# Final layer norm of a graph layer with experts: the closing add on GpSimd, gamma read from a PSUM bank

## The diff under test

VectorE no longer adds `G`: its product increments a new semaphore, and GpSimd, after its last indirect store, waits for that and adds `G` in place for each late group, then increments the semaphore on which ScalarE's store waits. Before the late groups VectorE copies gamma once to the first 256 columns of a PSUM bank (`turn`, last used by the expert steps' transposes), and the late products read it there. The early groups are unchanged.

```diff
@@ gpsimd
                 pool.indirect_dma_start(moe_out[:, :], bass.IndirectOffsetOnAxis(ap=xs[s % XR][:, D:D + 1].bitcast(I32), axis=0),
                                         ys[u], None).then_inc(y_out[u], 16)
+
+            for g, (i, n) in enumerate(FGS):
+                u, r = g % FR, (LASTR if i == W - 1 else P)
+                pool.wait_ge(mix_weighed, g + 1)
+                pool.tensor_tensor(o_t[u][0:r, 0:n, :], o_t[u][0:r, 0:n, :], G[0:r, i:i + n, :], ALU.add).then_inc(out_ready, 1)
@@ vector
-                dve.tensor_tensor(o_t[u][0:r, 0:n, :], z_t[g % 2][0:r, 0:n, :], over(gamma_sb[0:r, :], 0, [[0, n], [1, D]]), ALU.mult)
-
-            def mix_add(g):
-                i, n = FGS[g]
-                u, r = g % FR, (LASTR if i == W - 1 else P)
-                dve.drain()
-                dve.tensor_tensor(o_t[u][0:r, 0:n, :], o_t[u][0:r, 0:n, :], G[0:r, i:i + n, :], ALU.add).then_inc(out_ready, 1)
-
+                dve.tensor_tensor(o_t[u][0:r, 0:n, :], z_t[g % 2][0:r, 0:n, :], over(gamma_row[0:r, :], 0, [[0, n], [1, D]]), ALU.mult).then_inc(mix_weighed, 1)
+
+            gamma_row = turn[:, 0:D]
+            dve.wait_ge(xs_kept, STEPS)
+            dve.tensor_copy(gamma_row, gamma_sb)
             for g in range(len(FGS)):
                 mix_measure(g)
                 if g > 0:
                     mix_times(g - 1)
                 mix_scale(g)
-                if g > 0:
-                    mix_add(g - 1)
             mix_times(len(FGS) - 1)
-            mix_add(len(FGS) - 1)
```

More of the change, by code:

```diff
@@ L478, in build @@
         out_ready = sem("out_ready")
+        mix_weighed = sem("mix_weighed")
         stored = sems("stored", FR)
```

## The computation

```python
x = x + _L0_gnn_ref(_layernorm(x), src, dst, edge_weight, W, bias)   # two hops of a sparse sum
h = _layernorm(x)
y = h + moe(h)                       # two of 16 experts per node, weighted
mu, var = mean(y, -1), variance(y, -1)
x = x + (y - mu) / sqrt(var + EPS) * gamma + beta
```

## Baseline

| | |
|---|---|
| time, median of 3 runs | 2982.89 us (2975.61 to 2986.1) |
| profiled execution | 2983.04 us, its span 2981.2 us |
| TensorE busy | 2730.3 us, 92% |
| VectorE busy | 1296.6 us, 43% |
| ScalarE busy | 394.6 us, 13% |
| GpSimd busy | 1775.0 us, 60% |

### Its profile

The page is one execution under the profiler, slowest core; times in us unless marked ns, Lnnn a source line. Parts: engine busy times, 40 slices in busy tenths (PEclk is TensorE's granted clock), DMA queues, the critical chain, the costliest instruction groups (busy, mean ns, idle before and its releaser), DMA issues.

```text
span 2981.2 us, 35992 instructions
## 1 busy us (share of the span) xinstructions
PE 2730.3 (92%) x10988; PEld 1908.2 (64%) x10988; DVE 1296.6 (43%) x3101; ACT 394.6 (13%) x1028; POOL 1775.0 (60%) x1835
## 2 busy tenths in 40 slices
PE   3899687789999999899999999999999997999995
PEld 1468555556666666465655555544588886999994
DVE  6567534544455455434334443310154433343565
ACT  2510000000000000000000000000054332333442
POOL 5777777777777777777777777774023222332330
PEclk9999898899999999999999999999999997999997
DMA  9788656555655655556666554322376547888894
GB/s 288 151 276 294 224 179 199 175 176 166 205 195 179 210 184 189 193 169 192 182 195 183 172 155 134 93 80 87 121 229 179 162 145 209 255 247 248 289 304 158
DMA packets 487052, 571.85 MB, mean 192 GB/s; under 512 B 92503, under 2 KB 391133, under 8 KB 486574
## 3 DMA queue, kind: packets, MB, share of 16 engines
q1 hardware_dynamic: 233618, 367.07, 40.0%
q10 hardware_dynamic: 191148, 173.81, 18.1%
q0 software_dynamic: 62096, 28.66, 3.8%
HBM read 372.95 MB, written 200.56 MB: 192 GB/s over the span
## 4 chain that ended last, share of the span: by engine, by line
PE 87%; issue 5%; DVE 3%; DMA 2%; ACTq 1%; SPq 1%; DVEq 1%; POOL 0%; ACT 0%; POOLq 0%
PE row L1455 35%; PE row L1458 18%; PE col L1468 9%; PE col L1481 8%; PE row L1561 6%; PE col L1570 6%; PE row L1418 2%; PE eq L1552 1%; ACTq L766 1%; DMA adj<-zeros 1%; PE row L1510 1%; POOL slot_in L741 0%; DVE room L1140 0%; PE col L1592 0%; PE col L1411 0%
## 5 line engine op out<-in xcount | busy, mean ns | idle before, releaser
L731 POOL DMA_INDIRECT adj<-tot_all,idx_all x1612 | 1544.4, 958 | 512.1 <-issue 490.7
L1455 PE MATMUL row<-room 128*128 128x512 f32 x2352 | 1053.4, 609 | 109.6 <-issue 109.0
L1455 PEld LDWEIGHTS row<-room 128*128 128x128 f32 x2352 | 458.2, 196 | 679.7 <-issue 677.7
L1458 PE MATMUL row<-room 128*128 128x256 f32 x2450 | 539.8, 380 | 4.7 <-DMA room<-adj 4.7
L1458 PEld LDWEIGHTS row<-room 128*128 128x128 f32 x2450 | 467.5, 191 | 90.2 <-issue 28.5
L1140 DVE TENSOR_TENSOR room<-row,room 128x256 f32<-128x256 f32 x49 | 20.8, 424 | 962.0 <-PE row L1458 962.0
L747 POOL DMA_INDIRECT moe_out<-room x113 | 133.8, 1184 | 304.8 <-DVE room L1334 300.3
L741 POOL DMA_INDIRECT slot_in<-room,pos_t x98 | 95.4, 973 | 328.8 <-DVE pos_t L1241 306.2
L1481 PE MATMUL col<-room 128*128 128x256 f32 x1254 | 284.7, 384 | 0.7 <-DVE room L1140 0.7
L1468 PE MATMUL col<-room 128*128 128x256 f32 x1196 | 266.8, 381 | 15.8 <-DVE room L1140 15.8
L1150 DVE TENSOR_TENSOR G<-col,G 128x512 f32<-128x512 f32 x234 | 161.5, 690 | 271.0 <-PE col L1481 137.7
(11 more groups left out here) (194 smaller groups left out, 1602.7 us busy)
## 6 DMA issues: line engine op xcount, KB each, us to landing
room<-adj SPq DMA_DIRECT2D x422, 448.0 KB, 3.8
adj<-zeros ACTq DMA_DIRECT2D x45, 3136.0 KB, 14.0
room<-in_L_ffn_w SPq DMA_DIRECT2D x110, 512.0 KB, 5.0
adj<-tot_all,idx_all POOLq DMA_INDIRECT x1612
room<-adj SPq DMA_DIRECT2D x159, 128.0 KB, 2.3
room<-adj SPq DMA_DIRECT2D x45, 384.0 KB, 3.3
room<-slot_in SPq DMA_DIRECT2D x113, 129.0 KB, 4.1
room<-in_L_ffn_b SPq DMA_DIRECT2D x113, 128.0 KB, 4.6
```

The source lines that it names most:

```text
L731: pool.indirect_dma_start(adj[:, :], bass.IndirectOffsetOnAxis(ap=idx_all[:, col:col + 1], axis=0), tot_all[:, col:col + 1], None).then_in ...
L1455: last = pe.matmul(row_bank[w % 2][:, :].rearrange("p (h d) -> p h d", h=2), block_, yz(s), start=(s == 0), stop=(s == W - 1))
L1458: last = pe.matmul(row_bank[w % 2][:, D:2 * D], block_, yz(s)[:, 1, :], start=(s == 0), stop=(s == W - 1))
```

## Timing with the edit

Run time went up by 0.7%.

The changed kernel takes 3003.08 us (median of 5 runs, 3001.02 to 3006.72), the kernel before 2983.01 us (5 runs, 2975.61 to 2986.1). The ratio is 1.007, with a 95% interval from 1.0059 to 1.0082: slower by 20 us, where 2982.5 us had been forecast. The profiled execution took 3002.67 us, its span is 3000.9 us, 19.7 us over the span before.

A forecast was written before the change was run, and what follows sets the result against it. The prediction took the chain of VectorE, ScalarE and TensorE over the last 45 us as the only stake. Its terms, -1.2 + 0.7 + 0.2 = -0.3 us, gave 2982.5 us, range 2977 to 2989.

The forecast's parts named there:

- Everything before the late groups keeps its order: The change acts only on the last 45 us of a 2981 us span; everything earlier, GpSimd's scatters included, is unaffected.
- The last add stays on the path: End of chain: last add, now on GpSimd, about 1.4 us in place of 0.69, plus 0.2 us for the hop.
- The final store: End of the program: the last store takes 2.9 us from issue to landing, as before the change.
- The add of 1.76 us in the chain: Late groups: taking the add at 2970.00 off VectorE gains 1.2 us, not 1.76; the next product waits for ScalarE's normalisations.
- The other side: Late groups: GpSimd adds at four to five times VectorE's time queue up, ScalarE blocks; about 2994 us, chance 0.05.

## Review

### Why the prediction was wrong

The measured outcome, 3003.08 us against 2983.01 us, is the sum of three costs of giving the adds to GpSimd, none of which had a term in the forecast of 2982.5 us: slower indirect stores, 9.0 us, a VectorE that is held beside the adds, 7.5 us, and a drain of GpSimd that is no longer hidden, 7.0 us. What the moved adds gain is under the scatter of the runs. The three costs come from later runs, in which the whole change cost 23.0 us (3005.03 against 2982.03) and not 20.1; that difference is open.

**Everything before the late groups keeps its order, so only the end of the chain is at stake.** This step failed first and cost most. The order was kept, the durations were not. With a tensor add in GpSimd's program its 1612 indirect stores into the adjacency matrix take 967 ns each and not 958, from 23 us on. The kernel before with a single add of 128x1 elements on GpSimd after all its stores, and nothing else, took 2990.46 us against 2981.48: 9.0 us. By itself 1612 times 9 ns is 14.5 us of GpSimd's time; TensorE's row sums, which read the matrix, came to their last large matmul 8.1 us later in the mean of four profiles with a tensor add on GpSimd than of four without, so the rest is hidden. What makes the store slower inside GpSimd is open. That the add is there at all, and not its run, is what matters, since the stores run before it; a further iota in the same place, a kind that GpSimd's program already has, left 958 ns and 2980.35 us.

**The last add stays on the path, at twice VectorE's time and a hop; the rest of the adds on GpSimd costs nothing.** The size was near: 1.26 us for the last add against an estimate of 1.4, 3.42 us against 1.76 for the large ones, a ratio of 1.8 to 1.9. The hop from the end of the last product to the start of the add was 0.08 us against an estimate of 0.2. What the step left out is that the two engines exclude each other. GpSimd's add reads two tensors from SBUF, and a VectorE instruction with two inputs in SBUF stands still until the add has ended: the square of six numbers per partition took 3.35 us in place of 0.17. The changed kernel with those vectors in PSUM took 2997.48 us against 3005.03: 7.5 us. The Trainium skill, SBUF — State Buffer, section "Who interferes with whom", says: "A DVE instruction with two SBUF inputs contends with a GpSimd instruction that reads SBUF". The trace agrees: 3.35 us beside the add, and 0.17 us beside it with one input in PSUM. The change itself had moved gamma to PSUM, for the product. In the changed kernel no product ran beside an add (the one before the first large add ends at 2967.96, the add runs from 2968.03 to 2971.45, and the next product starts at 2975.36), so no run shows that this spared anything. It left the small vectors in SBUF, which come right behind the product and so beside the add.

**The final store, 2.9 us from issue to landing, is the same.** The store was, it was issued at 2991.34 and had landed by 2993.6. The end was not: the program closes when the slowest engine has drained, and GpSimd's drain ends 9.3 us after its last instruction. Before, that instruction was a store at 2920.36, 57 us ahead of the end of VectorE's last add, and the drain was hidden; after, it is the last add itself, and the drain ends at 3000.7, 7 us after everything else. The kernel before with nothing but a wait that keeps GpSimd to the end took 2988.44 us against 2981.48: 7.0 us.

**The add of 1.76 us in the chain is worth 1.2 us, as the next product then waits for ScalarE.** This step held. From the last scale instruction of the four-tile group to the start of its product it was 3.37 us in the kernel before and 2.17 us in the changed one, where the product waits for ScalarE: 1.2 us less. It is 2.17 us too with the small vectors in PSUM. What all the moved adds gain together is too small for the run times. With the hold of VectorE taken away, the kernel is 15.45 us over the kernel before (2997.48 against 2982.03), and the two other costs make 16.0 us of that, so about -0.5 us is left, against a forecast of -0.3 us, from medians whose runs scatter by several microseconds. In the traces the stretch from GpSimd's last store to the end of the last add took 54.85 us in that kernel and 55.35 to 57.92 us in the five profiles with the adds on VectorE, which points the same way.

**The other side, a GpSimd add at four to five times VectorE's time, about 2994 us.** It did not occur. The time ended on that side by three other ways, and further out.

None of the three costs is the cause alone: 9.0, 7.5 and 7.0 us are of like size, and what the change could gain was of the order of one microsecond.

### What to carry to other kernels

Before work is given to an idle engine, look at three things outside of the work's own duration: which instructions of other engines will run beside it and where their inputs lie, when this engine's program used to end and how long its last drain takes, and whether the engine's other instructions keep their duration once a new kind of instruction is in its program. The first is read from the two timelines side by side, the second from the end block, the third from the mean durations of groups far away from the edit. Where a GpSimd instruction that reads SBUF must run beside VectorE, give VectorE at most one input in SBUF for the whole length of it, the smallest vectors included.

### What the runs showed of the hardware

- GpSimd's drain at the end of its program ended 9.3 to 9.4 us after its last instruction in the seven profiles in which it followed a store, an iota or an add directly (shown as 10.5 to 10.7 us, as it is shown from before that instruction's end), and took 9.3 us when it began 55 us after the last store. ScalarE's took 0.15 us, VectorE's 0.7 us with its last instruction in it, TensorE's 2.0 to 3.6 us.
- An indirect store took 958 ns in the four profiles without a tensor add on GpSimd and 967 ns in the four with one, whether the add was run once on 128x1 elements or seven times on up to 128x1536. The reason is open.
- A VectorE instruction with two inputs in SBUF, on six elements per partition, took 3.35 us while GpSimd added 128x1536 elements in 3.42 us, and ended with it; with one of its inputs in PSUM it took 0.17 us beside such an add.
- A VectorE product of 128x1536 elements took 1.75 us with gamma in PSUM and 1.76 us with gamma in SBUF.
